# A context load issued earlier, weight transposes issued later, and the owners of routed tiles read once

**Trace summary.** How to read it: one execution, slowest core, us unless ns; L and a number is a source line. 1 busy time by engine, 2 the same in 40 slices (tenths; PEclk the granted TensorE clock), 3 DMA queues, 4 the chain that set the end, 5 groups by cost and what they waited for, 6 DMA issues and landing times. The chain is left out here.

```text
span 1722.0 us, 29300 instructions
## 1 busy us (share of the span) xinstructions
PE 1587.8 (92%) x10826; PEld 829.3 (48%) x10826; DVE 973.1 (57%) x1947; ACT 709.2 (41%) x1311; POOL 824.3 (48%) x853
## 2 busy tenths in 40 slices
PE   5769999999877999899999989999999999999998
PEld 3336665665443444345656544444444444444443
DVE  5736666778736999845665543377454333211146
ACT  3268888888855655532232321211111111222221
POOL 3478887877853545443452434344333532112134
PEclk9989999999878999999999999999999999999999
DMA  6745444322333555444554426447454754477746
GB/s 182 160 102 112 99 106 109 93 67 72 92 73 84 110 119 114 93 86 86 96 120 95 78 74 156 110 105 153 92 101 101 154 101 95 109 173 172 168 138 195
DMA packets 453955, 195.68 MB, mean 114 GB/s; under 512 B 395500, under 2 KB 418286, under 8 KB 453816
## 3 DMA queue, kind: packets, MB, share of 16 engines
q1 hardware_dynamic: 448136, 175.19, 46.0%
q0 software_dynamic: 5680, 18.62, 4.1%
HBM read 77.17 MB, written 22.81 MB: 58 GB/s over the span
## 5 line engine op out<-in xcount | busy, mean ns | idle before, releaser
L1109 POOL TENSOR_TENSOR a_pl<-a_prob,a_ph 128x512 f16<-128x512 f32 x256 | 295.2, 1166 | 72.7 <-ACT a_prob L996 72.3
L1199 DVE TENSOR_REDUCE a_mx<-bank 128x2 f32<-128x512 f32 x256 | 173.3, 686 | 97.1 <-PE bank L690 95.5
L140 PE MATMUL bank<-XTh,d_whs 128*128 128x512 f16 x512 | 194.9, 381 | 4.2 <-PEq L89 2.4
L141 PE MATMUL bank<-XTl,d_whs 128*128 128x512 f16 x512 | 194.7, 380 | 0.0
L142 PE MATMUL bank<-XTh,d_wls 128*128 128x512 f16 x512 | 194.6, 380 | 0.0
L995 ACT ACTIVATE a_ph<-bank 128x512 f16<-128x512 f32 x256 | 153.9, 601 | 73.3 <-PE bank L710 35.9
L2384 POOL CAST d_cut<-d_raw 128x512 f16<-128x512 f32 x90 | 56.2, 624 | 227.7 <-DMA d_raw<-in_L_ffn_sw 146.8
L996 ACT ACTIVATE a_prob<-bank 128x512 f32<-128x512 f32 x256 | 154.4, 603 | 0.0
L2304 DVE TENSOR_TENSOR d_hid<-d_hid,bank 128x512 f32<-128x512 f32 x64 | 43.9, 686 | 172.1 <-PE bank L142 168.2
L2295 ACT ACTIVATE d_hid<-bank 128x512 f32<-128x512 f32 x64 | 38.2, 597 | 204.7 <-PE bank L142 204.7
L2299 ACT ACTIVATE d_hh<-d_hid 128x512 f16<-128x512 f32 x64 | 40.3, 630 | 194.7 <-DVE d_hid L2304 194.7
(11 more groups left out here) (349 smaller groups left out, 3996.4 us busy)
## 6 DMA issues: line engine op xcount, KB each, us to landing
d_raw<-in_L_ffn_w SPq DMA_DIRECT2D x48, 256.0 KB, 3.1
d_raw<-in_L_ffn_sw SPq DMA_DIRECT2D x42, 256.0 KB, 3.1
made<-e_y SPq DMA_DIRECT2D x39, 256.0 KB
a_stage<-in_L_ffn_w_fc SPq DMA_DIRECT2D x32, 256.0 KB, 2.9
a_stage<-in_L_ffn_w_proj SPq DMA_DIRECT2D x32, 256.0 KB, 3.1
a_fbuf<-in_ctx SPq DMA_DIRECT2D x16, 256.0 KB, 3.5
rows<-f_cut SPq DMA_DIRECT2D x16, 256.0 KB, 2.5
out_x<-X SPq DMA_DIRECT2D x16, 256.0 KB, 2.4
```

Source lines behind the costliest of these rows:

```text
L140: nc.tensor.matmul(out_ap, lhi, rhi, start=first, stop=False)
L141: nc.tensor.matmul(out_ap, lhi, rlo, start=False, stop=False)
L1109: nc.gpsimd.tensor_tensor(pl[:, n % NP, :], prob[:, n % 2, :], ph[:, n % NP, :], ALU.subtract).then_inc(ev["L"], 1)
L1199: nc.vector.tensor_reduce(mx[:, h, tt, half, 2 * (g % 4):2 * (g % 4) + 2], bank[BS + m % 2][:, :].rearrange("p (r k) -> p r k", r=2), AX_X ...
```

**Starting point.**

| what | value |
|---|---|
| timed executions | 1728.70, 1724.03, 1728.61 us; median 1728.61 |
| profiled execution | span 1722.0 us (no time other than its span is recorded for it) |
| busy over the span | TensorE 1587.8 us (92%), VectorE 973.1 (57%), GpSimd 824.3 (48%), ScalarE 709.2 (41%) |
| 81.7 to 95.5 us | TensorE busy 1.68 of 13.80 us, granted clock 0.73 |
| 95.5 to 101.5 us | TensorE busy 5.46 of 6.00 us, granted clock 0.50 |
| 101.5 to 107.5 us | TensorE busy 5.02 of 6.00 us, granted clock 0.98 |
| 1475 to 1655 us (routed tiles) | TensorE busy 166.82 of 180.00 us, granted clock 1.00 |
| reads of `owner` in that stretch | 77, of 0.30 / 0.53 / 0.72 us (least, median, most), and 0.15 us of register work behind each |

**Reference program.**

```python
# layer 0, attention (32 heads of 16, 8 key/value groups), per batch
q = X @ Wq.T + bq; k = ctx @ Wk.T + bk; v = ctx @ Wv.T + bv
w = softmax(where(mask, -inf, q k / sqrt(16)))
x = x + tanh(g_xattn[0]) * ((w @ v) @ Wo.T + bo)
# ... layer 0 feed-forward (ternary weights), layer 1 linear attention ...
# layer 1, feed-forward: a shared expert and 8 routed experts, top 2 of each token
shared = silu(x @ sw1.T) * (x @ sw2.T) @ sw3.T
scores = sigmoid(x @ router_w.T); top = top_k(scores + expert_bias, 2)
for e in range(8):
    h1, h2 = split(x @ w12[e].T)
    routed += combine[:, e] * ((silu(h1) * h2) @ w3[e].T)
x = x + tanh(g_ffn[1]) * (shared + routed)
```

**Patch.** The load of the fourth context (`load_ctx(3)`) is issued behind `place_x(2)`, ahead of `place_maxima(0, 1)`. The eight DMA transposes of the output weight, which stood in one run ahead of batch 0, are issued in pairs at steps 12, 14, 16 and 18 of batch 0, and the queue waits for them at the start of batch 4. In the routed tiles, `routed_up` and `routed_down` get the owner as an argument; it is read once per tile, one tile ahead, in front of `routed_turn`.

```diff
+    WO_AT = [12, 14, 16, 18]
...
+            def place_out(r):
+                sp.wait_ge(o_lo, r + 1)
+                sp.dma_start_transpose(woh[:, :, r * P:(r + 1) * P], cut4[:, r, 0, :]).then_inc(o_tp, 16)
+                sp.dma_start_transpose(wol[:, :, r * P:(r + 1) * P], cut4[:, r, 1, :]).then_inc(o_tp, 16)
...
             place_x(2)
+            load_ctx(3)
             place_maxima(0, 1)
-            for r in range(KC):
-                sp.wait_ge(o_lo, r + 1)
-                sp.dma_start_transpose(woh[:, :, r * P:(r + 1) * P], cut4[:, r, 0, :]).then_inc(o_tp, 16)
-                sp.dma_start_transpose(wol[:, :, r * P:(r + 1) * P], cut4[:, r, 1, :]).then_inc(o_tp, 16)
-            sp.wait_ge(o_tp, 16 * 2 * KC)
             for b in range(B):
                 f = b + 3
-                if f < B:
+                if 3 < f < B:
                     load_ctx(f)
+                if b == 4:
+                    sp.wait_ge(o_tp, 16 * 2 * KC)
                 for n in range(NS):
+                    if b == 0 and n in WO_AT:
+                        place_out(WO_AT.index(n))
...
-            def routed_up(j):
-                e = expert(j)
+            def routed_up(j, e):
...
-            def routed_down(j):
-                e = expert(j)
+            def routed_down(j, e):
...
+                    own = expert(0)
+                    old = own
                     for j in range(NT):
-                        routed_up(j)
+                        routed_up(j, own)
                         if j:
-                            routed_down(j - 1)
+                            routed_down(j - 1, old)
                         else:
                             pe.wait_ge(d_acc, LAST * BPC)
+                        old = own
+                        if j + 1 < NT:
+                            own = expert(j + 1)
                         routed_turn(j)
                     pe.wait_ge(e_y, NT - 1)
                     pe_gate(pe, s)
-                    routed_down(NT - 1)
+                    routed_down(NT - 1, old)
```

**After the run.** Run time went down by 1.7%.

The changed kernel takes 1697.74 us (median of 4 executions, 1692.71 to 1699.98), the kernel before 1726.32 us (4 executions, 1723.56 to 1728.70). The ratio is 0.9826, with a 95% interval of 0.9804 to 0.9847, so 30 us less (26 to 34). Forecast were 1705.5 us within 1700 to 1713.

A forecast was written before the change was run, and what follows sets the result against it. The prediction took TensorE to set the pace in both the attention stage and the routed tiles. It summed 1728.6 - 12 (attention stall) - 11 (routed gaps) = 1705.5 us, 8 times in 10 within 1700 to 1713.

The forecast's parts named there:

- the read ahead of the up half is exposed and the one ahead of the down half hidden: Routed tiles: owner read before `routed_up` leaves TensorE idle; the one before `routed_down`, behind queued 512-column matmuls, shows no gap.
- idle 12.2 us in 38 gaps of 0.32 us, so 11 us: Routed tiles: TensorE idles before each tile's first `routed_up` matmul; one read behind `routed_down`'s matmuls should save 11 us.
- GpSimd's wait for the fourth context, 12.0 us, goes with the load's place in the queue: Attention stage, batch 0, step 2: load issued near 76 us lands before GpSimd asks at 81.7 us, saving about 12 us.
- The stretch at a granted clock of 0.50 behind the stall: Attention stage, batch 0: the 6 us behind the stall ran at half clock; perhaps 1 us more gained.
- what late maxima gave back: Attention stage: displaced transposes might push the maxima of batch 1 or `place_x(3)`, giving back 1 us or so.
- the eight moved transposes cost 1 us or so: Sync queue, batch 0: some 10 us of transposes move to steps 12 to 18, where it waits anyway; 1 us at risk.
- nothing absorbs the two gains: Whole kernel: both stalls delay everything behind them, so the 12 and 11 us come off the total in full.
- The way to slower: Read ahead of transposes opens its own gap (+12 us), displaced transposes undo attention's gain: near 1739 us; slower given 0.02.

**Why the prediction was wrong: the gap in front of each tile was mis-sized.**

- **The main cause of the 30 us** is in the routed tiles. With the routed part alone the kernel took 1705.33 us against 1726.19, ratio 0.9881; in the traces the tiles' stretch shrank from 174.8 to 156.1 us with the whole change. The forecast had 11 us for it. The cause is the read of the owner that stood between a tile's transposes and the next tile's first matmul: it is now issued ahead of the transposes. The rest of the gain is the attention stage's stall: with that part alone the kernel took 1715.13 us, ratio 0.994.

- **That the read ahead of the up half is exposed and the one ahead of the down half hidden: right.** With one read per tile left right behind the transposes nothing changed (1725.09 us, ratio 0.9997). With two reads per tile, and only the first of them moved ahead of the transposes, 17.4 us were gained. The traces show why. Two rows of the kernel before, from 1545.0 to 1548.5 us, are the read for a down half and the register work behind it (least, median and most ns, first and last start):

```profile
L2457 PEldq TENSOR_LOAD <-d_owner x1: 583/583/583, 1546.0 to 1546.0; - x1
L2457 PEldq FUSED_REGOPS  x1: 151/151/151, 1546.6 to 1546.6; - x1
```

  It starts at 1546.0 us; the first matmul that needs it starts at 1547.67 us. The sequencer, which reads the owner and hands instructions over, runs that far ahead of the array while the queued matmuls last. At the transposes it seems to lose this lead, since it has to wait there for VectorE's product of the same tile. These are that product, in the timeline, and the read for the next up half, from 1544.0 to 1544.9 us, both of the kernel before:

```profile
1543.75 0.42 DVE L2699 TENSOR_TENSOR d_hid<-d_hid,bank 128x256 f32<-128x256 f32 x1 [2.55 <-ACT d_hid L2543]
```

```profile
L2457 PEldq TENSOR_LOAD <-d_owner x1: 304/304/304, 1544.2 to 1544.2; - x1
```

  The product ends at 1544.17 us, the read starts at 1544.21, the transposes start at 1544.42 and the next matmul only at 1545.08. In 37 of the 38 tiles the read starts 0.05 to 0.06 us behind the end of the product (all but the first), and these exposed reads took 0.30 to 0.56 us. That fits the wait as what takes the lead, but the wait was not tried by itself. The read, 0.15 us of register work and a 0.02 us check fill 0.47 of the 0.87 us from the read's start to the next matmul; what fills the rest no row names. In the changed kernel the read for the next tile starts at 1543.9 us, and the transposes behind it at 1545.88 us.

- **The term "idle 12.2 us in 38 gaps of 0.32 us, so 11 us": this step failed.** The idle column counts from the modelled end of the last instruction. Ahead of these gaps that is a transpose, given as 0.273 us long, while what follows can start 0.109 us behind its start. So each gap hides 0.164 us more: 12.2 + 38 x 0.164 = 18.4 us, and 18.7 us were measured. The forecast also took 1.2 us off the 12.2 without a reason. The same number could have been read before the result from starts alone: 0.66 us from the transposes' start to that of the next matmul at one tile (1544.42 to 1545.08 us), where a stream has 0.22. Summed over the 38 tiles, what goes beyond 0.22 us is 18.6 us before and 0.1 us after. The Trainium skill, "Perfetto Trace Analysis", section "Tensor Engine Instruction (MATMUL, LD_WEIGHTS)", says that a TensorE instruction's reported end is an estimate from its size and not the array's; the overlapping 0.38 us durations at 0.22 us distance here agree with it.

- **That GpSimd's wait for the fourth context, 12.0 us, goes with the load's place in the queue: right, and its size about right.** The load was issued at 77.7 us in the changed kernel and landed 2.8 us later (3 to 4 us were forecast), and the wait is gone in all three kernels that issue it early. The batches shrank by 12.6 us in the trace with the whole change and by 8.7 in the one with the attention part alone, whose timed gain was 10.4 us (7 to 14), against the 12 forecast. The stretch at a granted clock of 0.50 behind the stall is gone too: from 95.5 to 101.5 us it is 1.00 in the changed kernel. What that gave, guessed at 1 us more, and what late maxima gave back, guessed at 1 us, can't be told apart in the times; the give-back was seen, as a wait of 0.6 us with the whole change and 2.2 with the attention part alone, against 0.3 before.

- **That the eight moved transposes cost 1 us or so: not contradicted, but that their move can gain was missed.** With the load alone moved, and the eight transposes left ahead of batch 0, ScalarE stood 3.7 us for a weight piece that the queue had sent late and TensorE 4.5 us behind it. That is one trace; the kernel took 1718.82 us, ratio 0.9951, against 0.994 with the transposes moved too, and this difference is within the noise.

- **That nothing absorbs the two gains: right.** The ratios of the two parts alone, 0.994 and 0.9881, multiply to 0.9822, and the whole change has 0.9826.

- **The way to slower, a read that is not hidden and opens a gap ahead of the transposes, with a time near 1739 us:** it did not appear. The transposes start 0.22 us behind the last matmul of the down half, in the changed kernel as before. Its price was also too high: the exposed read would have moved from one side of the transposes to the other, so a gap of its own would only have cancelled the tiles' gain, and with the attention stage's gain given back too the time would have stayed near that of before.

- **The range** began at 1700 us, 5.5 us below the forecast, and had no room for a term that is 7 to 8 us too small. The starting time added to the miss: the sum began at 1728.6 us, the median of three executions, and the kernel before has 1726.3 over four. Of the 7.8 us between 1705.5 and 1697.74 that is 2.3; from 1728.6 the measured 28.6 us of medians would have led to 1700.0, the very edge of the range.

**What to carry to other kernels.**

TensorE's idle column understates a bubble by the tail of the instruction ahead of it, the part of its given length that an unbroken stream overlaps (0.16 us in each gap here); size a gap from start to start against the same distance in an unbroken stream. In this kernel a register read on TensorE's sequencer cost nothing behind a run of long matmuls, and 0.42 to 0.78 us of the array's time right behind two short transposes that had waited for another engine. So look first at where such a read stands, and only then at how many there are. In a DMA queue that works in program order, a load that unblocks the first steps of a pipeline belongs ahead of anything needed only later. Look then at what else stands behind the work that was in its way: here the next weight pieces came 12 us later when the eight transposes stayed (99.8 against 87.7 us).

**What the runs showed of the hardware.**

- The granted clock ahead of batch 0 differed between executions of the same instructions: from 65 to 70 us it was 1.00 in the kernel before and 0.50 in the kernel with only the routed part changed, from 70 to 76 us 1.00 and 0.67. The first step of batch 0 lay at 77.4 to 79.7 us in the four traces with the old order of the queue, and at 80.0 to 81.6 us in the three with the early load.
- An owner read on TensorE's sequencer took 0.30 to 0.72 us in the kernel before (median 0.53) and 0.31 to 0.79 (median 0.39) in the changed one, with 0.15 us of register work behind it. The Trainium skill, "DMA: Bandwidth & Descriptors", section "Latency and other measured facts", puts the floor of a `tensor_load` near 600 ns. This case's traces do not agree: the shortest read took 297 ns, and most are below 600.
- Two 128-column float32 transposes, with the next weights at hand, were followed by the next matmul 0.22 us after the start of the first, at a granted clock of 1.00.
